# The first steps of two attentions: a tile's two maxima products on the two row halves of TensorE, and six zero matmuls per step in place of eight

## The edit

From step 5 up to step 10 the second half of a tile takes its operands from the high row half (rows 64 to 127) while the first half stays on the low one. Step 5 first waits until the exchanged copy of the first pair has landed. In steps 7 to 11 the zero matmuls stand only behind the second half, six of them, in place of four behind each half.

```diff
-WARM_FIRST = 4
+WARM_FIRST = 6
+BOTH_FROM = 5
...
                 if h % 2 == 1 and c == 0 and i == 0:
                     pe.wait_ge(swap_in[h // 2], 4 * DMA_INC)
+                if k == BOTH_FROM and i == 0:
+                    pe.wait_ge(swap_in[0], 4 * DMA_INC)
                 refill(r)
-                pe.matmul(ring[r % RING][:], low_rows(0, h)[:, c * P:(c + 1) * P],
-                          low_rows(1, h)[:, half(i)], start=True, stop=True).then_inc(S["ring_filled"], 1)
+
+                rows = high_rows if i == 1 and BOTH_FROM <= k < LEAD else low_rows
+                pe.matmul(ring[r % RING][:], rows(0, h)[:, c * P:(c + 1) * P],
+                          rows(1, h)[:, half(i)], start=True, stop=True).then_inc(S["ring_filled"], 1)
...
                     if i == 0 and turn_of_step(k) is not None:
                         turn(k, turn_of_step(k))
-                    if 2 * (PAIRS - 1) < k <= LEAD:
+                    if 2 * (PAIRS - 1) < k <= LEAD and i == HALVES - 1:
                         keep_clock_beside(pe, warm, pv, WARM_FIRST, first=True)
```

## What the kernel has to compute

```python
def _L0_conv_ref(x, w_qkv, b_qkv, w_proj, b_proj):
    ...
    attn = jnp.einsum('bhnd,bhmd->bhnm', q, k) * scale      # n = m = 1024, d = 12, 8 heads
    attn = jax.nn.softmax(attn, axis=-1)
    out = jnp.einsum('bhnm,bhmd->bhnd', attn, v)
    ...
x = x + _L0_conv_ref(_gn(x), ...)
x = x + _L1_conv_ref(_gn(x), ...)     # sampled keys and values, the same softmax(q k) v
x = x + _L2_conv_ref(_gn(x), ...)
x = x + _L3_conv_ref(_gn(x), ...)
```

## The kernel as it stood

| | us |
|---|---|
| time, median of 3 (lowest, highest) | 396.2 (396.11, 396.38) |
| the profiled execution's own time | 396.79 |
| its span on the slowest core | 394.9 |
| spans of the 8 cores | 390.1 to 394.9 |
| busy: PE, DVE, ACT, POOL | 355.2, 304.4, 205.2, 46.9 |
| DVE maxima (L471), 256 of them: busy, idle before them | 162.9, 15.4 |
| of that idle time, released by the maxima products (L299) | 13.9 |

### Its profile

One profiled execution on the slowest core, in us unless ns is written; L12 is line 12 of the kernel. 1 busy time (PEld: TensorE's weight loads), 2 busy tenths in 40 slices (PEclk: granted clock), 3 DMA queues, 4 the chain that ended last, 5 costly groups with the idle time before them and its releaser, 6 DMA issues. The chain is left out here.

```text
span 394.9 us, 7174 instructions; the slowest of 8 cores (390.1 to 394.9 us)
## 1 busy us (share of the span) xinstructions
PE 355.2 (90%) x2907; PEld 163.6 (41%) x2907; DVE 304.4 (77%) x554; ACT 205.2 (52%) x251; POOL 46.9 (12%) x81
## 2 busy tenths in 40 slices
PE   7999999999999699998999999999896899979983
PEld 2455433333333253564564333333332333335782
DVE  4576899999991448787678999999912499998872
ACT  1353577777777324402434777777774369620310
POOL 7960000000000000175000000000000300000000
PEclk9999999999999999999999999999999699997998
DMA  7098000000001010000791000000000899930001
GB/s 194 18 234 194 0 2 3 1 2 2 2 2 48 0 42 2 0 0 2 168 227 34 2 1 2 2 2 2 4 2 2 90 120 120 124 26 0 2 3 43
DMA packets 42825, 17.05 MB, mean 43 GB/s; under 512 B 38344, under 2 KB 40040, under 8 KB 42792
## 3 DMA queue, kind: packets, MB, share of 16 engines
q1 hardware_dynamic: 42456, 16.32, 24.1%
q10 hardware_dynamic: 336, 0.27, 0.2%
HBM read 6.96 MB, written 0.68 MB: 19 GB/s over the span
## 5 line engine op out<-in xcount | busy, mean ns | idle before, releaser
L471 DVE TENSOR_REDUCE l_maxima<-l_banks 128x1 f32<-128x512 f32 x256 | 162.9, 679 | 15.4 <-PE l_banks L299 13.9
L446 ACT ACTIVATE l_probs<-l_scores 128x1024 f32<-128x1024 f32 x128 | 127.9, 1025 | 48.3 <-PE l_scores L323 48.3
L335 PE MATMUL l_banks<-l_probs,v_ext_sb 128*32 128x256 f32 x1024 | 81.4, 391 | 0.3 <-ACT l_weighed L440 0.3
L323 PE MATMUL l_scores<-q_swapped_sb,k_swapped_sb 64*128 64x512 f32 x138 | 55.0, 458 | 1.3 <-ACT l_probs L446 1.2
L299 PE MATMUL l_banks<-k_swapped_sb,q_swapped_sb 64*128 64x512 f32 x128 | 50.8, 458 | 0.0
L299 PE MATMUL l_banks<-k_stack_sb,q_stack_sb 64*128 64x512 f32 x128 | 49.4, 453 | 0.7 <-DVE k_stack_sb L465 0.7
L323 PE MATMUL l_scores<-q_stack_sb,k_stack_sb 64*128 64x512 f32 x118 | 47.5, 459 | 2.4 <-ACT l_probs L446 1.5
L335 PEld LDWEIGHTS l_banks<-l_probs,v_ext_sb 128*32 128x32 f32 x1024 | 20.4, 108 | 41.8 <-ACT l_probs L446 23.9
L323 PEld LDWEIGHTS l_scores<-q_swapped_sb,k_swapped_sb 64*128 64x128 f32 x138 | 21.7, 184 | 28.4 <-issue 19.6
L558 POOL TENSOR_TENSOR two_heads_sb<-l_turned,l_inv 128x96 f32<-128x96 f32 x16 | 5.6, 350 | 219.3 <-DVE l_inv L504 219.3
L323 PEld LDWEIGHTS l_scores<-q_stack_sb,k_stack_sb 64*128 64x128 f32 x118 | 18.6, 184 | 30.1 <-issue 18.0
(11 more groups left out here) (261 smaller groups left out, 452.6 us busy)
## 6 DMA issues: line engine op xcount, KB each, us to landing
toeplitz_sb<-taps_rows SPq DMA_DIRECT2D x4, 1152.0 KB, 22.1
q_swapped_sb<-q_stack_sb SPq DMA_DIRECT2D x16, 256.0 KB, 5.5
k_swapped_sb<-k_stack_sb SPq DMA_DIRECT2D x16, 256.0 KB, 6.0
w_conv_sb<-conv SPq DMA_DIRECT2D x1, 432.0 KB, 6.9
x_quads_sb<-xhat_sb SPq DMA_DIRECT2D x4, 96.0 KB
out<-x_sb SPq DMA_DIRECT2D x2, 192.0 KB, 2.1
w_sb<-w SPq DMA_DIRECT2D x2, 144.0 KB, 5.4
proj_sb<-proj SPq DMA_DIRECT2D x16, 18.0 KB
```

The costliest lines, as they stand in the source:

```text
L323: ins = pe.matmul(scores[u % 2][:, i, :], rows(1, h)[:, c * P:(c + 1) * P], rows(0, h)[:, half(i)], start=True, stop=True)
L335: ins = pe.matmul(pv[32 * j:32 * j + 32, 0:QUARTER], v_ext[:, c, h, :], probs[:, u % PROBS, j * QUARTER:(j + 1) * QUARTER], start=(c == 0) ...
L446: act.activation(probs[:, u % PROBS, :], scores[u % 2][:].rearrange("p i n -> p (i n)"), ACT.Exp).then_inc(S["exp_done"], 1)
L471: ins = dve.tensor_reduce(maxima[:, h % 2, c, i:i + 1], ring[r % RING][:], AX.X, ALU.max)
```

## Expected

TensorE was taken to bound steps 7 to 11, VectorE the rest from step 12. Savings of 2.9 us per attention less a stall of about 1 us leave 1.9, 3.8 in all: 392.4 us, range 390.4 to 394.4.

## On the chip

Change in run time: -0.76%.

| | before | after |
|---|---|---|
| time, median, us | 396.29 | 393.35 |
| lowest to highest, us | 396.04 to 397.44 | 392.27 to 394.69 |
| ratio after / before, 95% interval | | 0.9924 (0.991 to 0.9939) |
| span of the slowest core, us | 394.9 | 391.2 |
| DVE maxima: idle before them, us | 15.4 | 13.6 |

The account below looks back on a forecast made before the run.

Parts of the forecast that it names:

- 0.23 us for each of steps 5 and 6: Steps 5 and 6 of each attention: products on different row halves run together, saving about 0.23 us per step.
- 1.23 us for a step in place of 1.94: TensorE's step: paired products 0.43 us plus six zero matmuls about 0.80 us, 1.23 us in place of 1.94.
- the stall in step 11: Step 11's first unit waits for the shift's DMA, queued behind the q and k exchange: about 1 us per attention.
- That the exchange causes the stall: Ahead of step 11: the shift's DMA queues behind the exchange of q and k, with traffic until about 38.8 us.
- the prediction's step-by-step sum without a stall: Start of step 11 near 37.8 us in place of 40.4, step 12 near 39.5 for 42.36: 2.9 us per attention.
- Kept to the end: From step 12 VectorE bounds the attention at about 0.62 us per half; time won earlier is kept to the end.
- The way to the slower side: Stalls ahead of steps 8 and 11 lower TensorE's clock, losing the gain and 2 us more: 398 us; chance slower 0.06.

Follow-up runs that it names:

- the late exchange: The changed kernel with the exchange of the third and fourth pair issued behind the first head's shift instead of ahead of it: 391.09 us, ratio 0.9863 to the kernel before.

## Review

### Why the prediction was right in its direction and short in one term

- **The main cause.** In steps 7 to 11 of each attention TensorE ran four matmuls of a zero tile behind each maxima product and set the pace at 1.94 us per step. With six behind both products a step takes TensorE 1.42 us when the products stay on the same rows, and 1.2 to 1.3 us on two row halves. That is the gain: with the zero matmuls alone changed and both products on the same rows, the kernel took 392.26 us against 393.35 for the whole change (the intervals overlap), and step 11 began at the same instant in both (20.97 and 20.96 us behind the attention's first maxima product on cores 0, 2, 4 and 6; 21.95 before). By the rows, 0.32 of the 0.52 us per step is the zero matmuls' own time (twice 0.54 us for four, then 0.76 for six) and 0.20 comes from the products standing next to each other (0.66 us in place of twice 0.43); no run changed one without the other.
- **The row halves give nothing in this kernel as it stands.** The prediction counted 0.23 us for each of steps 5 and 6 and 1.23 us for a step in place of 1.94, without asking which part of that the pair (the two products on different row halves) was needed for. All that the pair saves falls into a wait ahead of step 11. There the first unit needs the shift, the row maxima that a small DMA writes into q, and that DMA stands in the queue behind the exchange, the DMAs that copy q and k to the other row half. The wait is 1.46 us with the pair and 0.64 us without it on core 0. With the zero matmuls left as they were, the row halves gave 394.82 us and brought step 11 forward by 0.45 to 0.54 us per attention, because the zero matmuls kept the two products apart in steps 7 to 10. Once the exchange no longer holds the shift back, step 11 comes 0.79 to 0.84 us earlier with the row halves than without them.
- **The step that was mis-sized is the stall in step 11.** The prediction put it at about 1 us: it counted to the end of the DMA traffic, 38.8 us in the profile before, and took the shift's issue to move by at most 0.8 us. In that profile the shift landed only at 39.3 us, 20.9 behind the first maxima product. With the change the issue moved by 1.08 us and the landing by 0.06 us, so the stall was 1.33 to 1.55 us on cores 0, 2, 4 and 6 and 0.66 to 0.91 us on the others. The first four saved 1.51 us per attention in place of 1.9, 3.0 us in all, the others 4.2. The time is that of the slowest core, which was core 0 or 6 in five of the six executions after the change; 3.0 us is close to the 2.9 measured and short of the 3.8 forecast.
- **That the exchange causes the stall was right, and a run shows it.** With two of the four pairs exchanged behind the shift, the shift landed 2.0 us after its issue in place of 3.3 to 4.2, no wait was left, and the time fell to 391.09 us. Step 11 then started at 19.5 us, where the prediction's step-by-step sum without a stall had it (37.8 - 18.4 = 19.4). Inside step 11 the prediction saved only two zero matmuls, about 0.25 us; it saved 0.52, as the products there stand next to each other too. To step 12 the saving without a stall was 2.9 to 3.0 us per attention, as forecast.
- The Trainium skill, "DMA: Bandwidth & Descriptors", section "Queues, rings and completion order", says that each DMA engine takes the descriptors of a ring in order; this trace agrees: on cores 0, 2, 4 and 6 the shift's 8 KB landed 20.9 us behind the first product whether issued at 17.8 or at 16.7, and on all cores 1.3 to 2.2 us sooner after its issue with half of the exchange moved behind it.
- **Kept to the end: right.** Once past step 12 the exponentials keep their distances to within 0.1 us, so what is won ahead of step 12 reaches the end of the attention.
- **The way to the slower side did not happen.** The prediction's rival was that the new stalls let TensorE's granted clock fall; it stayed at 1.00 through the 1.46 us pause.
- **What stays open.** The time is that of the slowest of eight cores. The slowest core's span fell by 3.7 us and the median core's by 5.4 (392.15 to 386.75), more than these stages account for; the rest lies in stretches that the change does not touch and that differ from core to core by 2 to 3 us, in the profile before as well. One of them goes with the clock: from the last exponential of the first attention to the first maxima product of the second, five cores before took 60.4 to 60.5 us, and the three whose granted clock fell there 61.9 to 62.6.

### What to carry to other kernels

Ask of a shortened stretch what else must arrive at its end, and whether that moves with it: here the small DMA behind a full queue landed when the queue drained, 20.9 us behind the first product on four of the cores, whether issued at 17.8 or at 16.7. Put a small, urgent transfer ahead of bulk that is needed much later; here that was worth another 2 us. And before crediting a change of two parts to its more ingenious part, run the plain one alone: six zero matmuls behind both products, in place of four behind each, gave all of it.

### What the runs showed of the hardware that was not expected

- The exchange between the row halves drains later on cores 0, 2, 4 and 6 than on the others: the shift behind it landed 4.1 to 4.2 us after its issue there and 3.3 to 3.6 us on cores 1, 3, 5 and 7 in the first attention after the change, and step 11 of the second started 0.6 us apart. With the late exchange the difference is 0.1 us.
- At the end of the first attention TensorE pauses for 2.13 us ahead of the last projection. The granted clock fell to its lower level (0.50, 1.2 GHz) within 1.5 us of the pause's end on seven cores after the change and on three before. On core 1 the projection then took 1.18 us in place of 0.69, and the stretch from the last exponential to the second attention's first maxima product 60.96 us in place of 60.48. Timeline of PE on core 1, before:

```profile
130.47 0.69 PE L345 MATMUL l_banks<-l_out_pairs,proj_sb 24*96 24x256 f32 x8 [2.13 <-DVE l_out_pairs L508]
```

The same of after:

```profile
128.33 1.18 PE L350 MATMUL l_banks<-l_out_pairs,proj_sb 24*96 24x256 f32 x8 [2.13 <-DVE l_out_pairs L513]
```

Windows of core 1 after (PEclk is the third column from the end):

```profile
127.00:128.00 1.00, 0.00 (x0) 0.00 (x0) 0.51 (x3) 0.95 (x1) 0.35 (x1) 1.00 0.00 0
128.00:129.00 1.00, 0.67 (x8) 0.41 (x8) 0.27 (x1) 0.00 (x0) 0.00 (x0) 0.63 0.00 0
129.00:130.00 1.00, 1.00 (x10) 0.28 (x3) 0.42 (x1) 0.00 (x0) 0.00 (x0) 0.50 0.00 0
```

The pause is the same 2.13 us in all profiles. With the row halves alone changed the clock fell there on two cores; in each of the three other runs with six zero matmuls behind both products it fell on seven. So in these six profiles the fall goes with the moved zero matmuls; why it does is not shown.
